# A graph-attention block: the f2 scores of the last chunk through DRAM, and two masks added by GpSimd

## The edit

For chunk 3 (unit 4), f2 no longer goes through a product. TensorE transposes it, ScalarE copies it out, one store writes it to DRAM, and two reads bring it back, each row repeated over 64 partitions. For units 3 and 4 GpSimd adds the mask to f1, into the score tile or the free `diag` buffer, and VectorE adds that sum to f2. The order of the calls changes on every compute engine; of those lists only the starts are shown.

```diff
-POOL_SPREADS, POOL_SHIFTS = (3, 4), (3,)
+MASK_BY_POOL, F2_BY_DMA, POOL_SPREADS, POOL_SHIFTS = (3, 4), (4,), (3,), (3,)
...
+        f2_rows = sb("f2_rows", [P])[0:len(F2_BY_DMA) * J]
+        f2_dram = nc.dram_tensor("f2_nodes", (P // N, len(F2_BY_DMA) * J, N), F32).ap()
...
             sp.dma_start(xr, x_rows).then_inc(s_xr, 16)
+            sp.wait_ge(f2_out, 1)
+            sp.dma_start(f2_dram.rearrange("b j m -> j b m"), f2_rows.rearrange("j (b m) -> j b m", m=N)).then_inc(s_f2_store, 16)
+            sp.wait_ge(s_f2_store, 16)
+            for b in range(P // N):
+                late = e1_all[b * N:(b + 1) * N, UNITS[F2_BY_DMA[0]][0] * HD:]
+                sp.dma_start(late, f2_dram[b:b + 1].broadcast_to([N, len(F2_BY_DMA) * J, N])).then_inc(s_f2, 16)
...
+            def mask_late_f1(u):
+
+                pool.wait_ge(f_out, len(TERM_COPIES))
+                pool.wait_ge(s_mask, 1)
+                pool.wait_ge(scorew_out, HD - 1)
+                if u in F2_BY_DMA:
+                    pool.wait_ge(s_done, u - 1)
+                place = diag[:, u % 2].rearrange("p (j m) -> p j m", m=N) if u in F2_BY_DMA else heads_of(e1_all, u)
+                g_.tensor_add(place, mask_b, f_of(u, 0).unsqueeze(2).broadcast_to([P, J, N])).then_inc(f1_masked, 1)
...
             w_low(2)
+            wo_low(0)
             w_low(3)
-            wo_low(0)
             wo_low(1)
-            wo_low(2)
+            mask_late_f1(3)
             spread_late_f2(3)
             x_low(1)
             h_low(0, 0)
             h_low(0, 1)
-            h_low(0, 2)
+            wo_low(2)
             less_max(3)
             wo_low(3)
+            h_low(0, 2)
             h_low(0, 3)
-            spread_late_f2(4)
             x_low(2)
-            x_low(3)
             h_low(1, 0)
+            mask_late_f1(4)
...
+            def f2_copy():
+                act.wait_ge(f2_turned, 1)
+                copy(f2_rows, ps[0:f2_rows.shape[0], 7, 0:P]).then_inc(f2_out, 1)
...
+                if u in F2_BY_DMA:
+                    dve.wait_ge(s_f2, 32)
+                    dve.wait_ge(f1_masked, MASK_BY_POOL.index(u) + 1)
+                    v_.tensor_add(e, e, diag[:, u % 2].rearrange("p (j m) -> p j m", m=N)).then_inc(sm1, 1)
+                    return
                 dve.wait_ge(s_done, u + 1)
+                if u in MASK_BY_POOL:
+                    dve.wait_ge(f1_masked, MASK_BY_POOL.index(u) + 1)
+                    v_.tensor_add(e, psum, e).then_inc(sm1, 1)
+                    return
...
-                mm(place, ident_b, mask_b.rearrange("p j m -> p (j m)")[:, 0:place.shape[1]], start=True, stop=False)
+                if u not in MASK_BY_POOL:
+                    mm(place, ident_b, mask_b.rearrange("p j m -> p (j m)")[:, 0:place.shape[1]], start=True, stop=False)
...
-                mm(place, block_ones, diag[:, u % 2, 0:place.shape[1]], start=False, stop=True).then_inc(s_done, 1)
+                mm(place, block_ones, diag[:, u % 2, 0:place.shape[1]], start=u in MASK_BY_POOL, stop=True).then_inc(s_done, 1)
+
+            def f2_transpose():
+
+                pe.wait_ge(f_out, len(TERM_COPIES))
+                t = UNITS[F2_BY_DMA[0]][0]
+                pe.wait_ge(s_const, 2)
+                nc.tensor.transpose(ps[0:len(F2_BY_DMA) * J, 7, 0:P], f12[:, t:, :, 1].rearrange("p t h -> p (t h)"), ident).then_inc(f2_turned, 1)
...
             first_attend(0, 3)
-            score_spread(3)
             first_attend(1, 2)
             first_attend(1, 3)
+            score_spread(3)
...
-            score_spread(4)
...
```

More of the change, by code:

```diff
@@ L139, in build @@
         diag_ready, shifted = ([sem(n + "_v"), sem(n + "_p")] for n in ("diag_ready", "shifted"))
+        f2_turned, f2_out, s_f2_store, s_f2, f1_masked = (sem(n) for n in ("f2_turned", "f2_out", "f2_store", "load_f2", "f1_masked"))
         scaled = sem("scaled")
@@ L380, in _ @@
             add_b2(0)
+            x_low(3)
             h_low(2, 0)
@@ L385, in _ @@
             h_low(2, 3)
+            h_low(3, 0)
             inverse_1(0)
-            h_low(3, 0)
             add_b2(1)
@@ L392, in _ @@
             inverse_2(0)
+            add_b2(2)
             inverse_1(1)
-            add_b2(2)
-            inverse_2(1)
             add_b2(3)
             inverse_1(2)
+            inverse_2(1)
             add_b2(4)
@@ L581, in _ @@
             score_weights_copy()
+            xw_copy(0)
             w_high(2)
-            xw_copy(0)
+            xw_copy(1)
             w_high(3)
-            xw_copy(1)
             scores_low(0)
             wo_high(0)
-            wo_high(1)
             scores_low(1)
@@ L591, in _ @@
             exp_1(1)
+            x_high(1)
             xw_copy(2)
             pt_copy()
-            wo_high(2)
+            wo_high(1)
             xw_copy(3)
             exp_1(2)
-            x_high(1)
+            wo_high(2)
             h_exps(0, 0)
@@ L606, in _ @@
             h_ramp(0, 2)
+            h_high(0, 1)
             h_exps(0, 3)
-            h_high(0, 1)
             h_ramp(0, 3)
+            y_high(1, 0)
             h_high(0, 2)
-            y_high(1, 0)
             wo_high(3)
             y_high(1, 1)
+            f2_copy()
+            exp_1(3)
             h_high(0, 3)
             x_high(2)
-            exp_1(3)
             h_exps(1, 0)
-            x_high(3)
+            h_exps(1, 1)
             h_ramp(1, 0)
+            h_ramp(1, 1)
+            w_copy(0, 1)
             w_copy(0, 0)
+            h_high(1, 0)
+            h_high(1, 1)
             pt_high(3, 0)
-            h_high(1, 0)
-            w_copy(0, 1)
             pt_high(3, 1)
-            h_exps(1, 1)
             h_exps(1, 2)
-            h_ramp(1, 1)
             h_ramp(1, 2)
             h_exps(1, 3)
-            h_high(1, 1)
+            scores_2(0)
             h_high(1, 2)
             h_ramp(1, 3)
-            scores_2(0)
             y_high(2, 0)
@@ L639, in _ @@
             exp_1(4)
+            x_high(3)
             o_exps(0)
@@ L642, in _ @@
             h_ramp(2, 0)
-            w_copy(1, 1)
-            w_copy(1, 0)
             ot_copy(0)
             h_exps(2, 1)
+            w_copy(1, 0)
             pt_high(4, 0)
+            pt_high(4, 1)
+            w_copy(1, 1)
+            relu(0)
+            h_ramp(2, 1)
             h_high(2, 0)
-            h_ramp(2, 1)
-            relu(0)
             h_exps(2, 2)
+            h_exps(2, 3)
             h_ramp(2, 2)
             h_high(2, 1)
-            pt_high(4, 1)
+            h_ramp(2, 3)
+            scores_2(1)
             h_high(2, 2)
-            h_exps(2, 3)
-            scores_2(1)
-            h_ramp(2, 3)
             exp_2(1)
@@ L661, in _ @@
             pt2_copy(1)
-            h_high(2, 3)
             y_high(3, 1)
             o_exps(1)
-            w_copy(2, 0)
[L666 to L670, removed]
+            h_high(2, 3)
+            h_exps(3, 0)
+            h_exps(3, 1)
+            h_ramp(3, 0)
+            h_ramp(3, 1)
+            ot_copy(1)
+            w_copy(2, 0)
+            h_high(3, 0)
+            w_copy(2, 1)
+            h_high(3, 1)
             h_exps(3, 2)
-            w_copy(2, 1)
             h_ramp(3, 2)
-            h_high(3, 0)
-            h_high(3, 1)
             relu(1)
-            h_high(3, 2)
             scores_2(2)
+            exp_2(2)
             h_exps(3, 3)
-            exp_2(2)
             h_ramp(3, 3)
             pt2_copy(2)
+            h_high(3, 2)
             h_high(3, 3)
@@ L686, in _ @@
             ot_copy(2)
+            w_copy(3, 1)
             scores_2(3)
-            w_copy(3, 1)
             exp_2(3)
@@ L701, in _ @@
             warm_root()
+            root_1(3)
             relu(4)
-            root_1(3)
             root_2(2)
@@ L706, in _ @@
             root_1(4)
+            root_2(3)
             norm_act(2)
-            root_2(3)
             root_2(4)
@@ L1002, in _ @@
             split_a()
+            mask()
             score_weights_v(0)
@@ L1005, in _ @@
             score_weights_v(1)
-            mask()
             score_weights_v(2)
@@ L1014, in _ @@
             maxima_1(1)
+            sums_1(0)
             scores_1(2)
-            sums_1(0)
             inverse_z1(0)
+            sums_1(1)
             scale_1(0)
-            sums_1(1)
+            inverse_z1(1)
             leaky_1(2)
-            inverse_z1(1)
             maxima_1(2)
@@ L1025, in _ @@
             pt_copy()
+            f_copy(2)
             sums_1(2)
@@ L1028, in _ @@
             scale_1(2)
-            f_copy(2)
             h_finish(0, 0)
@@ L1034, in _ @@
             scores_1(3)
+            leaky_1(3)
             h_finish(0, 2)
-            leaky_1(3)
             h_finish(0, 3)
@@ L1044, in _ @@
             h_finish(1, 0)
+            h_finish(1, 1)
             score_sum_2(0, 0, 1)
+            score_sum_2(0, 1, 1)
             score_sum_2(0, 0, 0)
+            score_sum_2(0, 1, 0)
+            spread_g2(0)
             pt_low(3, 0)
```

(227 more changed lines are left out.)

## What the kernel has to compute

```python
def _gat_heads(x, adj, W, a):
    O = W.shape[-1]
    Wh = jnp.einsum('bnf,hfo->bhno', x, W)
    f1 = jnp.einsum('bhno,ho->bhn', Wh, a[:, :O])
    f2 = jnp.einsum('bhno,ho->bhn', Wh, a[:, O:])
    e = f1[:, :, :, None] + f2[:, :, None, :]
    e = jnp.where(e > 0, e, LEAKY_ALPHA * e)
    e = jnp.where(adj[None, None] > 0, e, NEG_INF)
    attn = jax.nn.softmax(e, axis=-1)
    return jnp.einsum('bhnm,bhmo->bhno', attn, Wh)
...
h = jax.nn.elu(_gat_heads(enc_inputs, adj, W_heads, a_heads))
h = jnp.transpose(h, (0, 2, 1, 3)).reshape(B, N, -1)
out = jax.nn.elu(_gat_heads(h, adj, W_out[None], a_out[None])[:, 0])
ffn = jnp.maximum(out @ w1 + b1, 0.0) @ w2 + b2
y = ffn + out
...
x = _layernorm(x + layer(x), axis=-1)   # layer() ends with its own layer norm of y
```

## The kernel as it stood

| | |
|---|---|
| time, median of 3 runs | 110.99 us (110.89 to 111.77) |
| the profiled execution's own time | 111.8 us |
| its span on the slowest core | 110.0 us |
| spans of the eight cores | 106.1 to 110.0 us |
| TensorE busy in the span | 100.8 us (92%) |
| VectorE busy | 80.7 us (73%) |
| ScalarE busy | 80.2 us (73%) |
| GpSimd busy | 57.5 us (52%) |

### Its profile

How to read it: one execution, slowest core, us unless ns; L and a number is a source line. 1 busy time by engine, 2 the same in 40 slices (tenths; PEclk the granted TensorE clock), 3 DMA queues, 4 the chain that set the end, 5 groups by cost and what they waited for, 6 DMA issues and landing times. The chain is left out here.

```text
span 110.0 us, 2085 instructions; the slowest of 8 cores (106.1 to 110.0 us)
## 1 busy us (share of the span) xinstructions
PE 100.8 (92%) x702; PEld 94.0 (85%) x702; DVE 80.7 (73%) x247; ACT 80.2 (73%) x168; POOL 57.5 (52%) x51
## 2 busy tenths in 40 slices
PE   4999998899999999999999999999999999889700
PEld 4999977799899999989999999999999999559400
DVE  3299444975488878959994945579961989999991
ACT  4332519893799989999649899966999536669960
POOL 4273706243846999988014429981059428156000
PEclk9999999855999999999999999999999999999985
DMA  2799989995000000000000000000000000002042
GB/s 49 189 271 336 276 274 340 355 339 210 9 0 0 6 3 0 0 0 6 0 0 0 0 0 6 0 0 0 0 9 3 0 0 3 0 0 95 0 184 102
DMA packets 3194, 8.43 MB, mean 77 GB/s; under 512 B 360, under 2 KB 624, under 8 KB 2928
## 3 DMA queue, kind: packets, MB, share of 16 engines
q1 hardware_dynamic: 3168, 8.29, 23.4%
q10 hardware_dynamic: 16, 0.01, 0.0%
HBM read 7.25 MB, written 1.05 MB: 75 GB/s over the span
## 5 line engine op out<-in xcount | busy, mean ns | idle before, releaser
L327 POOL TENSOR_TENSOR h_lo<-h_full,h_hi 128x512 fp32r<-128x512 f32 x16 | 20.8, 1309 | 13.8 <-ACT h_hi L405 13.8
L1316 PE MATMUL ps<-Wo_hi,h_hi 128*128 128x256 f32 x64 | 17.1, 295 | 0.0
L1317 PE MATMUL ps<-Wo_lo,h_hi 128*128 128x256 f32 x64 | 16.3, 281 | 0.0
L847 DVE SCALAR_TENSOR_TENSOR h_full<-h_full,ps 128x512 f32<-128x512 f32 x16 | 10.9, 685 | 6.0 <-ACT h_full L485 5.9
L480 ACT ACTIVATE h_full<-ps 128x512 f32<-128x512 f32 x16 | 9.5, 598 | 5.1 <-PE ps L1297 2.8
L1289 PE MATMUL ps<-Y_hi,W_hi 128*128 128x256 f32 x48 | 13.0, 299 | 0.0
L1322 PE MATMUL ps<-Wo_hi,h_lo 128*128 128x256 f32 x64 | 12.6, 289 | 0.0
L1290 PE MATMUL ps<-Y_hi,W_lo 128*128 128x256 f32 x48 | 12.2, 282 | 0.0
L1317 PEld LDWEIGHTS ps<-Wo_lo,h_hi 128*128 128x128 f32 x64 | 12.1, 189 | 0.1
L1316 PEld LDWEIGHTS ps<-Wo_hi,h_hi 128*128 128x128 f32 x64 | 12.1, 188 | 0.1
L485 ACT ACTIVATE h_full<-h_full,ones 128x512 f32<-128x512 f32 x16 | 11.4, 719 | 0.2
(11 more groups left out here) (141 smaller groups left out, 290.1 us busy)
## 6 DMA issues: line engine op xcount, KB each, us to landing
place_x<-in_x_nodes SPq DMA_DIRECT2D x3, 512.0 KB, 13.9
place_xT<-in_x_cols SPq DMA_DIRECT2D x4, 256.0 KB, 10.3
place_Wo<-in_W_out SPq DMA_DIRECT2D x1, 1024.0 KB, 12.6
xr<-in_x_rows SPq DMA_DIRECT2D x1, 1024.0 KB, 18.8
place_W<-in_W SPq DMA_DIRECT2D x3, 256.0 KB, 7.0
out<-xr SPq DMA_DIRECT2D x3, 256.0 KB, 2.1
w_sb<-in_w SPq DMA_DIRECT2D x1, 512.0 KB, 14.9
rows_sb<-in_rows SPq DMA_DIRECT2D x1, 384.0 KB, 15.8
```

Source lines behind the costliest of these rows:

```text
L327: g_.tensor_sub(h_lo[:, h], h_full[:, h], h_hi[:, h].bitcast(F32)).then_inc(h_lo_s, 1)
L847: v_.scalar_tensor_tensor(h_full[:, h], h_full[:, h], -1.0, ps[:, h], ALU.mult, ALU.max).then_inc(h_elu, 1)
L1316: mm(place, h_hi[:, h, n], Wo_hi[:, h * OT + i], start=h == 0 and i == 0, stop=False)
L1317: mm(place, h_hi[:, h, n], Wo_lo[:, h * OT + i], start=False, stop=False)
```

## Forecast, written ahead of the run

The prediction took TensorE to bound the kernel where the change acts, from 30 to 90 us. It summed 110.99 - 1.2 = 109.8 us, with a range of 107.7 to 111.3 us.

## Measured

Faster: a run takes 1.2% less time than it did.

| | before | changed |
|---|---|---|
| median, first comparison (16 runs each) | 111.41 us | 110.31 us |
| ratio of the times, 95% interval | | 0.9881 (0.9848 to 0.9913) |
| median, repeated later (7 and 4 runs) | 108.83 us | 107.53 us |
| ratio of the times, 95% interval | | 0.9859 (0.9798 to 0.9919) |
| span of core 2, profiled execution, first / repeated | 106.1 us / - | 106.7 us / 104.8 us |

The changed kernel is 1.2% faster, and again by 1.4% when the comparison was repeated at a time at which both kernels ran 2.6 to 2.8 us faster than before. The ratios leave out the slow runs and aren't quite those of the medians, which are 0.990 and 0.988.

A forecast was written before the change was run, and what follows sets the result against it.

The forecast's parts named there:

- The main cause: TensorE, busy for 59.85 of 60 us from 30 to 90 us on core 2: instructions taken from it shorten the span.
- The size: Of net 1.65 us of TensorE busy time, 1.1 to 1.3 us counted, since durations overlap their neighbours.
- the two mask products: Mask products removed from TensorE: 0.8 us by the group's busy time.
- The pair of spread products: Chunk 3's score-spread products removed from TensorE: 1.0 us, half of a group of four busy for 2.0 us.
- The store and reads through DRAM: About 2 us each, beginning some 8 us before their scores are needed, so they should stay off the path.
- The slowest core's clock: Core 7 at mean granted clock 0.62 from 22 to 30 us; expected to stay, hardly touched by the change.
- near 108: The time in us expected if the slow clock on the slowest core vanished.
- The order of calls: The new order of calls could add or lose several tenths of a microsecond.
- the strongest way to a slower time: Extra GpSimd addition before chunk 2's spread idles TensorE about 1 us at 25-30 us; low clock costs another: 112.2 us.

## Looking back

### Why the prediction was right, and where it wasn't

**The main cause, right in kind.** It was forecast that products taken from a TensorE that is busy for nearly all of 30 to 90 us shorten the time by about their own length. That was measured: with products of the removed sizes issued again and their result unused, the kernel took 108.60 us (0.9995 of before), without them 107.53 us (0.9859 of before). Core 2 shows the same 1.3 us at 43 us, at the last product and at the end of the span. Removing the work for chunk 3's scores from TensorE is the gain; the new order with the old scores took 108.50 us, 0.998 of before, and its interval holds 1.

**The size, right in the sum and wrong in its parts, which is partly luck.** The forecast counted 1.2 us out of a net 1.65 us of busy time; core 2 gained 1.3 us. 0.8 us was written for the two mask products by the busy time of their group. Chunk 2's gave 0.04 us or less, as TensorE got no further for it, and chunk 3's 0.23 us. The pair of spread products, put at 1.0 us, gave 0.86 us. Not in the sum at all was a wait of about 0.2 us that the products, issued again in the new order, brought along, because their PSUM bank had to be read out first. The kernel before has no such wait recorded at that pair, so how its 106.1 us became 104.8 us isn't shown term by term. What was cut from the busy time for overlap and the wait that was left out nearly made up for the mask products. The busy time of a group of overlapping matmuls was no measure here; what one cost was the distance between the starts of its neighbours.

**The store and reads through DRAM, right, with other numbers.** They were put at about 2 us each, some 8 us ahead of their use, and off the path. The store went out 9.3 us ahead; the reads were issued 1.23 us after it and landed 3.2 to 3.3 us later, some 4 us before VectorE took them.

**The slowest core's clock, wrong, and here the forecast was lucky.** It was expected to stay, and the prediction started from a time with it in. The slowest core's clock of 0.62 at 22 to 30 us followed a stretch (18 to 20 us) in which its TensorE was busy for 1.33 of 2 us. It stood in no execution of the changed kernel that was profiled, and when the kernel before was measured again, at 108.83 and 108.87 us, none of its cores ran over 108.3 us, where the profiled execution had one at 110.0 us. What the clock was in the other executions of the kernel before in the first comparison isn't recorded. The forecast of 109.8 us was near 110.31 us since the clock was lost elsewhere: in the profiled execution of the changed kernel it was 0.84 at 36 to 54 us on core 2, with TensorE busy all the while, and on cores 4 to 7, the slowest, it was low again after 60 us. Once it was gone, the kernel took 107.53 us; the prediction had put "near 108" for that. The page "TensorE: Matmul & The Clock Gate" of the Trainium skill, section "Seeing it yourself", tells of a current limit that takes a whole die to 13/16 of the clock under dense matmuls on several cores; the trace agrees with the level, 0.81 at 42 to 48 us on all eight cores. The page has it held while the load lasts, and there the trace differs: core 2 was back at 1.00 from 54 us on with TensorE as full, core 7 went from 0.81 to 1.00 and back to 0.83 at 60 to 66 us, and core 2 stood at 1.00 from 36 to 54 us when the kernel was run again. No run here names the limiter.

**The order of calls, the step that failed.** The prediction took it as an addition of several tenths either way. But the new scores in the old order took 114.08 us, 4.9% more than before. The order is worth nothing that can be told from zero alone and 6.5 us beside the new scores (114.08 to 107.53 us). Part of that was foreseen, as the strongest way to a slower time: GpSimd's mask addition ahead of the spread, with TensorE waiting 1.2 us (0.39 us in the kernel before). In the order that was shipped it doesn't happen, as VectorE copies f1 and f2 out three calls earlier (22.34 us against 24.05 us), so GpSimd starts the addition at 22.6 us instead of 24.3 us. What can be put down to one cause with a run behind it is another part: VectorE's product by 1/z for chunk 2 stood at 2.78 us instead of 0.69 us because two GpSimd subtractions, which make the low parts of x for chunks 2 and 3 (the x_lo pair), had started 0.13 us before it. TensorE then idled for 1.9 us, and on some cores the clock fell to 0.50. With GpSimd held back until that product was made, and nothing else moved, the kernel took 111.44 us: 2.6 of the 5.2 us that the new scores in the old order had cost were gone. The other 2.6 us stayed, with the 1.2 us wait before the spread and 1.3 us behind the chunk 3 scores still in the trace; how they share it wasn't tested.

The rule behind it is in the Trainium skill, page "SBUF — State Buffer", section "Who interferes with whom": a VectorE instruction with two inputs in SBUF and a GpSimd instruction that reads SBUF exclude one another, and whichever starts first keeps the shared port until its end. By that rule the trace agrees: 2.78 us behind a started GpSimd subtraction, 0.69 us when it is kept away. Chunk 3's score sum is a second such case made by the change itself, since its f2 now comes from SBUF: 1.20 us beside GpSimd in the old order, 0.68 us in the new one, which puts it where it goes undisturbed.

Not settled: which of the moves in the new order are needed. Exchanging only the mask addition and the spread in the old order gave 113.70 us, nearly nothing, since x_lo of chunk 1 stayed behind both; the early copy out and the split of the x_lo pair weren't tried one by one.

### What to carry to other kernels

Work taken from a full engine was worth the distance between its neighbours' starts, plus the waits that go with it, and nothing where the engine got no further for it. A new way of computing and the order of calls around it are to be judged together: here the first alone cost 4.9%, the second alone did nothing, and both gained 1.2%. When work moves to GpSimd, or an input of VectorE moves from PSUM to SBUF, lay both timelines side by side and look for VectorE instructions of two to four times their usual length.

### What the runs showed of the hardware

- VectorE's 128x512 product in SBUF took 0.69 us alone, 0.97 us in the kernel before and 1.67 us in the changed one when it met GpSimd in part, and 2.78 us when it started 0.13 us behind a GpSimd subtraction over 128x1024. It works the other way too: in the changed kernel GpSimd's x_lo subtraction took 2.86 us behind a started product and 2.37 us otherwise, and its spread 1.5 us instead of 1.05 us.
- One idle time of 1.9 us on TensorE was followed by a clock of 0.50 (1.2 GHz) on cores 0 and 7, and not on core 2 with the same idle time; the spans were 1.2 to 1.4 us longer there (111.7 and 111.5 us against 110.3 us).
- With TensorE busy throughout, core 2's clock was 0.81 to 0.86 from 36 to 54 us in one execution and 1.00 in another of the same kernel: 106.7 us against 104.8 us on core 2, more than the whole gain of the change.
